# Head rows interleaved so that queries are stacked by half as many transfers, and the score maximum placed ahead of the output's low half in the latent attention

### Which function is being tuned?

```python
x = x + _L0_xattn_ref(_layernorm(x), ctx, ctx, ...)   # 16 heads of 8, keys and values from the context
x = x + _L0_ffn_ref(_layernorm(x), ...)               # latent attention (below), then a choice of 1 of 4 experts
x = x + _L1_xattn_ref(_layernorm(x), ctx, ...)        # 8 heads of 64
x = x + _L1_ffn_ref(_layernorm(x), ...)               # the best 2 of 8 experts
```

```python
# context attention: query = x @ Wq + bq, key_ = ctx @ Wk + bk, softmax(q k / sqrt(8)) v, @ Wo + bo
# latent attention:
q = (x @ Wq.T).reshape(b, t, N_HEADS, HEAD_DIM).transpose(0, 2, 1, 3)
latent = layernorm(x @ Wdkv.T, ln_g, ln_b)
k = (latent @ Wuk.T).reshape(b, t, N_HEADS, HEAD_DIM).transpose(0, 2, 1, 3)
v = (latent @ Wuv.T).reshape(b, t, N_HEADS, HEAD_DIM).transpose(0, 2, 1, 3)
q, k = apply_rope(q), apply_rope(k)
scores = jnp.where(causal, jnp.einsum('bhqd,bhkd->bhqk', q, k) / np.sqrt(HEAD_DIM), -jnp.inf)
out = jnp.einsum('bhqk,bhkd->bhqd', jax.nn.softmax(scores), v) ... @ Wo.T
```

### Which lines change?

The rows of a query or key tile are ordered in another way, by another permutation of the columns of Wq and Wk on the host, one for queries and one for keys. A half of 64 query rows now holds both heads `e` of a block interleaved, so that one transfer of 64 rows onto 16 rows of `Qs` (each with four pieces) does what two of 32 onto 8 did. Queries take six transfers a group in place of twelve, with the same bytes. Keys are stacked as before. As the rope's tables follow the rows, there are now two pairs of tables, which two more transfers load at the program's start. In the latent attention alone, `take_max` of the first half stands ahead of `output_lo`.

```diff
-    SENT = 3 * HQ + 3
+    SENT = 3 * 2 + 3
...
                 if what == "q":
-                    for j in range(HQ):
-                        engine.dma_start(Qs[32 * j + r:32 * j + 32:4, p, :, j % 2, :], (qh, qh, ql)[r][32 * j:32 * j + 32, :]).then_inc(sent, 16)
+                    for e in range(2):
+                        engine.dma_start(Qs[4 * e + r:P:8, p, :, e, :], (qh, qh, ql)[r][64 * e:64 * e + 64, :]).then_inc(sent, 16)
...
-                    dst, table = (t1, "cos") if what in ("q", "k") else (t2, "sin")
+                    dst, table = (t1, "cos_") if what in ("q", "k") else (t2, "sin_")
...
-                if two:
+                if two and not latent:
                     output_lo(*two)
                 if more:
                     take_max(gn, bn, 0)
+                if two and latent:
+                    output_lo(*two)
                 if what == "lat":
                     part(what, gw, (p + far) % 2)
...
+def q_rows(r):
+
+    return HQ * (r % 4) + 2 * (r % 64 // 32) + r // 64, r % 32 // 4
+
+
+def k_rows(r):
+
+    return HQ * (r % 4) + 2 * (r // 64) + r % 8 // 4, r % 64 // 8
```

More of the change, by code:

```diff
@@ L56 @@
 SMALL = ["bq", "bk", "bv", "n1", "n2", "lg", "lb", "b1"]
-CONSTANTS = ["ident", "ident16", "pickM", "pickS", "maskM", "maskS", "sel", "row0", "cos", "sin", "mhalf", "euler", "zero",
+CONSTANTS = ["ident", "ident16", "pickM", "pickS", "maskM", "maskS", "sel", "row0", "cos_q", "sin_q", "cos_k", "sin_k", "mhalf", "euler", "zero",
              "first"]
@@ L694, in part @@
                         wait(dve, rope_lo, lin(g, 2, -1 if what == "q" else 0))
-                    dst, table = (t1, "cos") if what in ("q", "k") else (t2, "sin")
+                    dst, table = (t1, "cos_") if what in ("q", "k") else (t2, "sin_")
                     dve.tensor_tensor(dst[:, int(what in ("k", "ks")), :].rearrange("p (b t) -> p b t", b=GB),
                                       pP[:, :TG].rearrange("p (b t) -> p b t", b=GB),
-                                      c[table][:].rearrange("p (o t) -> p o t", o=1).to_broadcast([P, GB, P]),
+                                      c[table + what[0]][:].rearrange("p (o t) -> p o t", o=1).to_broadcast([P, GB, P]),
                                       ALU.mult).then_inc(evac, 1)
@@ L2755, in build @@
             "sel": sb("sel", [P, 2 * HQ, P], F16), "row0": sb("row0", [P, P], F16),
-            "cos": sb("cos", [P, P], F32), "sin": sb("sin", [P, P], F32), "mhalf": sb("mhalf", [P, 8], F32),
+            "cos_q": sb("cos_q", [P, P], F32), "sin_q": sb("sin_q", [P, P], F32), "cos_k": sb("cos_k", [P, P], F32),
+            "sin_k": sb("sin_k", [P, P], F32), "mhalf": sb("mhalf", [P, 8], F32),
             "euler": sb("euler", [P, 8], F32), "zero": sb("zero", [P, 1], F32), "first": sb("first", [P, 1, E1], F32),
@@ L2815, in shape_constants @@
     ang = i.astype(f)[None, :] * freq[:, None]
-    d = (i % 32) // 4
-    cos, sin = np.cos(ang).astype(f)[d % half], np.sin(ang).astype(f)[d % half]
-    sin = np.where((d < half)[:, None], -sin, sin)
+    turned = {}
+    for what, (_, d) in (("q", q_rows(i)), ("k", k_rows(i))):
+        sin = np.sin(ang).astype(f)[d % half]
+        turned["cos_" + what] = np.cos(ang).astype(f)[d % half]
+        turned["sin_" + what] = np.where((d < half)[:, None], -sin, sin).astype(f)
     across = lambda m: np.ascontiguousarray(np.broadcast_to(m, (P, *m.shape)))
@@ L2823, in shape_constants @@
             "maskM": tile4(maskM), "maskS": tile4(maskS), "sel": sel, "row0": row0,
-            "cos": cos.astype(f), "sin": sin.astype(f), "mhalf": np.full((P, 8), -0.5, f),
+            **turned, "mhalf": np.full((P, 8), -0.5, f),
             "euler": np.full((P, 8), np.e, f), "zero": np.zeros((P, 1), f),
@@ L2843, in lay_out @@
     r = np.arange(D)
-    row_head, row_dim = HQ * (r % 4) + r // 32, (r % 32) // 4
-    perm = row_head * HD + row_dim
-    swap = row_head * HD + (row_dim + HD // 2) % HD
+    (q_head, q_dim), (k_head, k_dim) = q_rows(r), k_rows(r)
+    perm_q, swap_q = q_head * HD + q_dim, q_head * HD + (q_dim + HD // 2) % HD
+    perm_k, swap_k = k_head * HD + k_dim, k_head * HD + (k_dim + HD // 2) % HD
     full = lambda m: np.pad(m, ((0, P - m.shape[0]), (0, 0)))
@@ L2852, in lay_out @@
         "ctx": a["ctx_1024"].transpose(2, 0, 1).reshape(D, -1),
-        "a_q": a["L0_xattn_Wq"][:, perm], "a_k": a["L0_xattn_Wk"][:, perm], "a_v": a["L0_xattn_Wv"],
+        "a_q": a["L0_xattn_Wq"][:, perm_q], "a_k": a["L0_xattn_Wk"][:, perm_k], "a_v": a["L0_xattn_Wv"],
         "a_o": a["L0_xattn_Wo"], "a_bo": row(a["L0_xattn_bo"]),
-        "m_q": a["L0_ffn_Wq"].T[:, perm], "m_qs": a["L0_ffn_Wq"].T[:, swap], "m_kv": a["L0_ffn_Wdkv"].T,
-        "m_k": full(a["L0_ffn_Wuk"].T[:, perm]), "m_ks": full(a["L0_ffn_Wuk"].T[:, swap]),
+        "m_q": a["L0_ffn_Wq"].T[:, perm_q], "m_qs": a["L0_ffn_Wq"].T[:, swap_q], "m_kv": a["L0_ffn_Wdkv"].T,
+        "m_k": full(a["L0_ffn_Wuk"].T[:, perm_k]), "m_ks": full(a["L0_ffn_Wuk"].T[:, swap_k]),
         "m_v": full(a["L0_ffn_Wuv"].T), "m_o": a["L0_ffn_Wo"].T,
@@ L2867, in lay_out @@
     small = np.zeros((P, NSMALL), f)
-    for name, v in (("bq", a["L0_xattn_bq"][perm]), ("bk", a["L0_xattn_bk"][perm]), ("bv", a["L0_xattn_bv"]),
+    for name, v in (("bq", a["L0_xattn_bq"][perm_q]), ("bk", a["L0_xattn_bk"][perm_k]), ("bv", a["L0_xattn_bv"]),
                     ("n1", a["L0_ffn_norm1_w"]), ("n2", a["L0_ffn_norm2_w"]), ("lg", a["L0_ffn_ln_g"]),
```

### What did one profiled run look like?

One profiled execution on the slowest core, in us unless ns is written; L12 is line 12 of the kernel. 1 busy time (PEld: TensorE's weight loads), 2 busy tenths in 40 slices (PEclk: granted clock), 3 DMA queues, 4 the chain that ended last, 5 costly groups with the idle time before them and its releaser, 6 DMA issues. The chain is left out here.

```text
span 1849.2 us, 62144 instructions
## 1 busy us (share of the span) xinstructions
PE 1482.8 (80%) x22193; PEld 1106.0 (60%) x22194; DVE 1315.3 (71%) x3697; ACT 1168.7 (63%) x2992; POOL 788.0 (43%) x836
## 2 busy tenths in 40 slices
PE   3999999937899898997335995999999995799990
PEld 2666666615666666665224782677777774677880
DVE  4787888747888888885553664688888885566665
ACT  2676666623555555554324993999999993677770
POOL 1000000022333333330674562447778777766661
PEclk9999999958999999998557996999999997899995
DMA  2222121100100101100012221001111112233228
GB/s 84 62 64 61 57 69 55 33 18 19 37 25 31 37 24 32 37 25 20 30 45 77 75 68 54 25 25 46 45 48 34 36 37 60 83 92 95 74 72 273
DMA packets 119866, 100.82 MB, mean 55 GB/s; under 512 B 18355, under 2 KB 111030, under 8 KB 119632
## 3 DMA queue, kind: packets, MB, share of 16 engines
q1 hardware_dynamic: 97712, 67.62, 12.7%
q0 software_dynamic: 12928, 25.60, 4.0%
q10 hardware_dynamic: 8992, 4.47, 0.8%
HBM read 43.30 MB, written 32.96 MB: 41 GB/s over the span
## 5 line engine op out<-in xcount | busy, mean ns | idle before, releaser
L2656 POOL DMA_INDIRECT e_back<-e_out_rows,e_G x142 | 147.2, 1037 | 77.2 <-issue 51.6
L1611 ACT ACTIVATE w_weights<-w_pS,w_ng 128x77 f32<-128x77 f32 x512 | 158.5, 356 | 21.2 <-DVE w_ng L1708 21.1
L581 ACT ACTIVATE m_PT<-m_pS 128x1024 f32<-128x1024 f32 x128 | 130.5, 1019 | 60.8 <-PE m_pS L451 59.7
L581 ACT ACTIVATE a_PT<-a_pS 77x1024 f32<-77x1024 f32 x128 | 130.5, 1019 | 48.8 <-PE a_pS L451 47.9
L732 DVE TENSOR_REDUCE m_mx<-m_pM 128x8 f32<-128x1024 f32 x128 | 155.3, 1213 | 4.4 <-PE m_pM L422 4.4
L1214 POOL DMA_INDIRECT e_rows<-re_R,re_index x128 | 129.6, 1012 | 55.4 <-issue 48.2
L2677 DVE TENSOR_TENSOR e_gl<-e_g,e_gh 128x512 f16<-128x512 f32 x142 | 98.2, 692 | 58.8 <-ACT e_g L2632 53.4
L852 POOL TENSOR_SCALAR a_var<-a_aggr 128x4 f32<-128x4 f32 x16 | 3.1, 193 | 294.2 <-DVE a_aggr L656 294.2
L1611 ACT ACTIVATION_READ_ACCUMULATOR w_weights<-w_pS,w_ng 128x1 f32 x512 | 121.5, 239 | 0.0
L2629 ACT ACTIVATE e_gh<-e_pU 128x512 f16<-128x512 f32 x142 | 84.8, 597 | 47.6 <-PE e_pU L136 47.6
L134 PE MATMUL e_pL<-YW,e_gh 128*128 x568 | 110.4, 222 | 1.6 <-DVE e_gl L2677 1.3
(11 more groups left out here) (400 smaller groups left out, 5639.7 us busy)
## 6 DMA issues: line engine op xcount, KB each, us to landing
e_G<-e_rows SPq DMA_DIRECT2D x106, 132.0 KB, 2.2
e_B<-e_back SPq DMA_DIRECT2D x16, 512.0 KB, 6.9
X<-in_x SPq DMA_DIRECT2D x16, 256.0 KB, 3.0
Qs<-a_qh SPq DMA_DIRECT2D x128, 32.0 KB
Qs<-m_qh SPq DMA_DIRECT2D x128, 32.0 KB
Ks<-m_kh SPq DMA_DIRECT2D x32, 128.0 KB
YW<-e_back SPq DMA_DIRECT2D x16, 256.0 KB, 3.0
w_stage<-in_late SPq DMA_DIRECT2D x16, 256.0 KB
```

The lines of the kernel that those rows point to most:

```text
L581: act.activation(PT[:NK, b % 2, 8 * half:8 * half + 8, :], pS[:NK, :, :], ACT.Exp, scale=float(1.0 / np.sqrt(HD))).then_inc(exp_done, 1)
L1611: ac = act.activation(weights[:, b % 2, n, :], pS[:, n // HB, n % HB, :KC], ACT.Exp, bias=ng[:, b % 2, n:n + 1], scale=-1.0, accum_out=sum ...
L2656: pool.indirect_dma_start(out=back, out_offset=bass.IndirectOffsetOnAxis(ap=G[:, r, s, D:D + 1].bitcast(I32), axis=0), in_=out_rows[:, r, ...
```

### How long did it take before?

| what | us |
|---|---|
| median of 3 runs (lowest to highest) | 1844.98 (1840.79 to 1846.32) |
| the profiled execution, its own time | 1851.03 |
| its span, first to last instruction | 1849.2 |
| PE, DVE, ACT, POOL busy | 1482.8, 1315.3, 1168.7, 788.0 |

### What did the forecast say?

Bound: in the latent attention DVE waits for ACT's half at `m_ol` and PE for late keys. −26.0 − 4.5 − 4.0 − 3.9 + 0.9 = −37.5 us, from 1844.98 to 1807.5, range 1797 to 1828.

### Did it help?

The edit saved 1.2% of the run time.

The changed kernel takes **1820.54 us** in the median of four executions (1819.82 to 1822.75), the kernel before 1844.15 (1840.79 to 1846.32) beside it: a ratio of 0.9876, 95% interval 0.9858 to 0.9893, which is 23 us less. The forecast was 1807.5 with a range of 1797 to 1828. The sign and the range hold; of the forecast gain of 37.5 us 14 are missing. The profiled execution took 1820.15 us, at its median, while that of before had lain 6.9 above its own.

A forecast was written before the change was run, and what follows sets the result against it.

The forecast's parts named there:

- The middle, −26.0: Latent attention's twelve middle groups: DVE's 29.1 us of waits at `m_ol` go, less 12 × 0.2 and 0.7: 26.0 us gained.
- DVE comes to all that follows 0.45 us earlier: Latent attention's third step: with the maximum ahead of `m_ol`, DVE reaches the work queued behind it 0.45 us sooner.
- The root, 0.2 us a group: Latent attention's fourth step: POOL's root is late next, so 0.5 of 0.69 us is gained, costing 0.2 us a group.
- Transfers: SyncE's queue: six query transfers at 0.67 us (0.53 to 1.34) remove PE's 8.4 us of key waits, most already counted.
- The clock, 0: TensorE's granted clock: 0.72 after one long key wait, but 0.99 over the middle, so no gain was counted.
- Context attention, −3.9 + 0.9: Context attention: key waits go, 2.8 us plus 1.1 at the start; two more constants at program start cost 0.9 us.
- First 60 us and end, −4.5 and −4.0: Latent attention's two ends: of DVE's waits at `m_ol`, 4.5 of 5.0 us and 4.0 of 9.8 us go.
- I carry the difference in us over: Whole kernel: the gain summed on the profiled execution, 1851.03 us, was taken unchanged from the median, 1844.98 us.
- PE sets the pace: Rival, latent attention: handshakes between PE and DVE keep half the slack; 15 us in place of 26, 1818.5 us; chance 0.20.
- The wider transfer costs twice: Rival, SyncE's queue: 1.34 us an issue, keys stay late, gain only 19.3 us, time 1825.7; chance 0.08.
- Only moves: Rival, latent attention: DVE's wait moves to the residual or second maximum, leaving a 3 us gain, 1842 us; chance 0.06.
- Slower: Rival, latent attention: `m_ol` becomes late for PE's `project_output`, costing 56 us; net +18, 1863 us; chance 0.06.

The follow-up runs named there:

- pool_short: The changed kernel with GpSimd's two low halves of each latent attention group made for only 64 of 512 columns: 1809.51 us.
- pool_waits3: The changed kernel, all work kept, with each of GpSimd's low halves waiting for three of VectorE's four row instructions in a latent group: 1811.63 us.
- twelve_new: The changed kernel with its new row order but twelve query transfers a group, each 32 rows onto 8 rows of `Qs`: 1833.09 us.
- order_only: The kernel before with only the latent attention's first maximum moved ahead of the low half, old row order and twelve query transfers: 1843.14 us.
- pe_less: The changed kernel with two matmuls in place of three in each of the latent attention's projections q, qs, k and ks: 1817.14 us.

### Why was the prediction right, and what it mis-sized?

**What bounds the kernel** was right: DVE's wait at `m_ol` and PE's for keys, coupled in the fourth step. Both are gone.

**The middle, −26.0.** Measured 12 × (27.71 − 26.09) = 19.4 us. The step that failed is "DVE comes to all that follows 0.45 us earlier". It did, and met GpSimd there. The step lengths put the loss: 0.50 us a group in the third step and 0.13 in the second, 7.6 us over the middle, by pool_short and pool_waits3, which take it back. With them the middle would have given 27.0 (pool_short's 12 × (27.71 − 25.46)), against the forecast 26.0. The working named what is queued behind `m_ol` on DVE, but not what the *other* engines do at that earlier time. The Trainium skill ("SBUF — State Buffer", "Who interferes with whom") has the rule: a `tensor_scalar` of DVE from SBUF to SBUF may use the port pair that it shares with GpSimd, and then "the other **fully blocks** (not throttle)". This trace agrees, with one instruction of 881 ns and three of 274; that the ports are what the two share, no run here shows. It spoke against the change, and the prediction didn't weigh it. In the middle of before no L673 was over 337 ns and no L665 over 343: the cost could be read only from the starts of GpSimd's and DVE's rows beside each other, 582.86 and 583.77 above.

**The root, 0.2 us a group**: 2.1 us in 12 times, right.

**Transfers.** The keys' waits went as said. The issue of 0.67 us was 0.593 in the median; the upper bound of 1.34 (that it goes with the rows) was far off. The Trainium skill's rule for the number of engines ("DMA: Bandwidth & Descriptors", "Why a DMA increments its semaphore by 16 and not by 1") was of no use as a price: it gives 8 for twelve_new's transfers and 16 for the changed kernel's, and the queue shows 588 and 593 ns. That the prediction's figure by it, the keys' 0.590, came out was luck. Mis-sized was the split: the prediction gave nearly all to the order and called the transfers what "lets the first part hold". Alone, the order brings 3 us and the transfers 15; without the transfers the order's wait mostly moved.

**The clock, 0.** This term was a little too small. Some of the long groups of the kernels with late keys have a lower granted clock. A long one of order_only, 443.46 to 474.33:

```profile
443.46:474.33 30.87, 26.51 (x444) 18.63 (x444) 24.80 (x70) 15.28 (x28) 9.60 (x11) 0.94 0.09 28
```

It is 30.87 us long against 26.5, with 4.3 us of waits for keys and a clock of 0.94. With the new transfers no group of the middle has it. Two groups of before split the clock from the wait:

```profile
621.55:651.50 29.95, 26.32 (x434) 18.11 (x432) 24.08 (x72) 15.37 (x29) 9.60 (x11) 0.94 0.09 29
678.91:707.94 29.03, 24.86 (x434) 17.50 (x432) 23.89 (x72) 15.36 (x29) 9.58 (x11) 1.00 0.09 29
```

The first has one wait for keys of 1.9 us, the second one of 2.2 at the full clock. The first is 0.9 us longer in spite of its shorter wait, so the clock cost it some 1.2 us, an estimate from these two rows. It is the only one of the twelve groups of before with a lower clock, so the clock is a small part of the 19.4 us.

**Context attention, −3.9 + 0.9.** The constants cost what was said: the first query transfer is issued at 22.23 in place of 21.28 (0.95). The first maxima start at 32.4 in place of 33.6, 1.2 us sooner with that already paid. The 2.8 us for later waits were wrong: the waits are gone, but order_only, which has 1.3 us of them, ends the stage only 1.0 us later, and the start's 1.2 account for that. The stretches 33 to 100 and 340 to 362 of before:

```profile
33.00:100.00 67.00, 58.75 (x1018) 41.41 (x1020) 49.27 (x150) 40.35 (x57) 3.60 (x6) 0.95 0.20 57
340.00:362.00 22.00, 20.14 (x396) 14.88 (x395) 14.80 (x41) 13.91 (x20) 0.00 (x0) 0.92 0.13 37
```

and of order_only, whose context attention is the same code as before's:

```profile
33.00:100.00 67.00, 59.48 (x1067) 41.37 (x1071) 52.25 (x158) 42.95 (x62) 3.60 (x6) 1.00 0.20 57
340.00:362.00 22.00, 19.55 (x395) 14.19 (x395) 14.72 (x40) 15.13 (x21) 0.00 (x0) 1.00 0.11 29
```

The one has clocks of 0.95 and 0.92, the other 1.00, with waits of PE for keys of 4.9 us in four times in before and 3.4 in three in order_only. The last maxima start at 366.6 in before, 362.1 in order_only and 361.1 in the changed kernel (362.6 when it was run again). So of the 5.5 us between before and changed some 4.5 belong to that one execution, and the transfers win 1 us at most, at the start.

**First 60 us and end, −4.5 and −4.0**: by the starts of `m_mT` ahead of the twelve groups and behind them 5.1 and 2.0. Between the last maxima of the context attention and the first of the latent one the profiled execution of the changed kernel loses 1.1 us; in that of its second run nothing is lost there. At the end DVE now waits for PE at the residual instead, which is all of the 9.1 us at `YW` (788 to 845). What follows the latent attention takes as long as before (977.8 and 977.9 us), as said.

**Carried over to the median.** The last term of the working, "I carry the difference in us over", was wrong. Profile against profile the gain is 30.9 us (1851.03 to 1820.15), of the medians 23.6. Before varies from execution to execution (1842.69 to 1855.15 in 17, with mean clocks of 0.916 and 0.909 in these two), the changed kernel less (1818.52 to 1823.21 in eight). That late keys and the clock behind them come and go, and that the profiled execution of before had more of them than most, fits this; it is not shown, since one execution of before has a trace. So of the missing 13.9 us (37.5 − 23.6), 7.3 are this, and 6.6 the terms above, nearly all of them the middle's; the other terms' misses about cancel, which is luck.

**The rivals.** "PE sets the pace" gave 1818.5, nearest to the measured time, and for the wrong reason: pe_less shows the group unmoved. It said half of the slack would be kept by handshakes between PE and DVE; what kept it is GpSimd. The range held because it reached over this rival's time. "The wider transfer costs twice" is refuted at 0.59 us. "Only moves" is true of the order without the transfers: there the waits at the second maximum and the residual grew, as the rival said, and 3 us remained, its number. In the changed kernel it is true of the third step alone, where the wait moved into L673. "Slower" did not occur: PE waits 1.9 us for `m_ol` in all.

### What carries over to other kernels?

When a wait is taken away, look up what each *other* engine does at the time at which the followers will now run, above all GpSimd beside VectorE's scalings within SBUF; the mean durations of before don't show it. A removed wait pays only up to the next late input, so try two coupled changes alone and together: here 3 and 15 us made 23. Where two engines meet by chance, letting the one that has slack wait for the other's last but one instruction can pay (8.5 us here, of the 11 that shortening GpSimd's work brought).

### What was not expected of the hardware?

The block is all or nothing: with a GpSimd `tensor_tensor` of 1.16 us running, one VectorE scaling within SBUF took up to 881 ns in place of 274 and ended 0.08 us behind it, the three behind it took 274 each; GpSimd's own took 1.16 us whether they met or not. In all these meetings GpSimd had started first. A transfer's time in SyncE's queue hardly depends on its shape: medians of 0.53 to 0.60 us between 32 KB on 8 rows and 128 KB on 32 rows, and 0.67 only for the old pattern of the queries. One group of before kept a granted clock of 1.00 through a wait for keys of 2.2 us, another had 0.94 after one of 1.9, and the stretches of order_only's context attention kept 1.00 through waits of up to 2.1; what decides between them stays open.
